# Dense inputs' products, VectorE's one-hot constants and the first weight fold moved in a recommender tower's prologue

## What was changed

The dense rows' weights are repeated by one matmul ahead of `pick_rows(0)` and not ahead of W2's transposes; the dense rows' products and their four drains go behind tile 0's moments. Their inputs lie in other storage. The filler matmul calls are 8, 4 and 6 where they were 8, 4, 2 and 12. VectorE's split of the dense weights stays behind the one-hots of tile 1, and ScalarE's last step of it goes behind `sums(0)`. The first fold goes ahead of the tables' split. The ones of `block_e` are written by ScalarE and not by VectorE; unused cells are zeroed ahead of the bias wait; ScalarE's second zeroing of `block_e` comes earlier. The spread of later ids is issued ahead of W_top2's load.

```diff
...
-        w_dense = acts[0:DC].rearrange("p c b -> p (c b)")[:, 0:N1]
-        w_repeat = acts[0:DC].rearrange("p c b -> p (c b)")[:, N1:N1 + DR]
+        w_dense = odd[0:DC, free_at + TILES * DR:free_at + TILES * DR + N1]
+        w_repeat = odd[0:DC, free_at + TILES * DR + N1:free_at + TILES * DR + N1 + DR]
+        dense_cols = odd[:, free_at:free_at + TILES * DR].bitcast(BF16)
...
         F_SPREAD = F_IDS + 1
-        F_DENSE = F_SPREAD + -(-2 * NX // 4)
-        F_W2T = F_DENSE + 4
+        F_W2T = F_SPREAD + -(-2 * NX // 4)
...
         HALF = 6
-        F_T1 = F_M0 + 2 * HALF + 1
+        F_DENSE = F_M0 + 2 * HALF
+        F_T1 = F_DENSE + 5
         PER_TILE = 2 * HALF + C1 + 1
...
         N_FOLD, N_FOLD_T, N_FOLD_CROSS = 35, 16, 17
-        WARM_UP = (8, 4, 2, 12)
+        WARM_UP = (8, 4, 6)
...
                 sp.dma_start(gram[N_AU:G1, 1, :], rows[G0:GT * T0, :]).then_inc(gram_in, 16)
+                if k + 2 < TILES:
+                    spread_ids(sp, k + 2, ids_rest[:, k * NX * P:(k + 1) * NX * P])
                 if k == 0:
...
                     sp.dma_start(wt2[:], w_top2.rearrange("(c p) n -> p c n", p=P)).then_inc(wt2_in, 16)
-                if k + 2 < TILES:
-                    spread_ids(sp, k + 2, ids_rest[:, k * NX * P:(k + 1) * NX * P])
...
             nc.gpsimd.iota(row_i[:, CH:], pattern=[[1, MORE]], base=XP * CH, channel_multiplier=MORE).then_inc(row_ready, 1)
+            nc.gpsimd.memset(ones_col[:], 1.0).then_inc(one_ready, 1)
...
-                at, step = (T0 * RW + R1) * 2, RW * 2
+                at, step = 0, 2 * DR
...
+                nc.vector.memset(view(dense_cols, at + 9 * DC, [step, TILES], [1, DC]), 0.0).then_inc(dense_parts, 1)
...
             def dense_weights_left():
...
+            def cells_unused():
+                for row, n, f0 in ((R_AA, GA, 0), (R_UU, GA, GA), (R_TT, GT, T0)):
+                    nc.vector.memset(view(cin, f0 * RW + row, [RW, n], [1, n_pairs(n)]), 0.0).then_inc(no_cells, 1)
+                nc.vector.memset(view(cin, R_ONE, [RW, NF]), 0.0).then_inc(no_cells, 1)
...
                 view(w1_raw, GA * NF, [1, GA], [NF, GA]), w1_ready)
+            cells_unused()
             dve.wait_ge(b_in, 32)
...
-            def cells_unused():
...
             def fold(row, n, f0, groups, l0, nl, x0, xi, xl):
...
             def fold_weights():
-                dve.wait_ge(drained, F_CIN_A)
-                fold(*FOLD_AA_U)
                 dve.wait_ge(drained, F_CIN_U)
...
-            def ones_row(tile):
-                at = tile * 2 * UB * RS + R_ONE
-                nc.vector.memset(view(pairs[:].rearrange("p u b r -> p (u b r)"), at, [RS, 2 * UB]),
-                                 1.0).then_inc(init_ready, 1)
-            def ones(tile):
-                dve.wait_ge(odd_zeroed if tile else zeroed, UNITS // 2)
-                blocks = block_e[:, 2 * tile:2 * tile + 2].rearrange("p u b q f -> p (u b q f)")
-                for q in range(Q):
-                    nc.vector.memset(view(blocks[q * K:(q + 1) * K], q * QS, [Q * QS, 2 * UB], [QS - 1, 2]),
-                                     1.0).then_inc(init_ready, 1)
-                ones_row(tile)
-                dve.wait_ge(init_ready, (tile + 1) * N_INIT)
+            def ones_row(u, n):
+                nc.vector.memset(view(pairs_flat[u], R_ONE, [RS, n * UB]), 1.0).then_inc(init_ready, 1)
...
             def split_tables():
...
                     dve.wait_ge(consts, N_CONSTS)
-                    dve.wait_ge(drained, F_DENSE)
+                    dve.wait_ge(drained, F_W2T)
                 elif k == 1:
...
                 products_t(k, 0)
+                if k == 1:
+                    dve.wait_ge(ring_full, F_DENSE + 4)
+                    ones_row(3, 1)
                 products_au(k, 1)
...
             one_hot(0)
-            ones(0)
-            cells_unused()
+            ones_row(0, 2)
+            dve.wait_ge(drained, F_CIN_A)
+            fold(*FOLD_AA_U)
             split_tables()
...
+            dve.wait_ge(hot_ready, 2 * N_HOT)
+            ones_row(2, 1)
             dense_weights_left()
-            dve.wait_ge(hot_ready, 2 * N_HOT)
-            ones(1)
             for k in range(1, TILES):
...
-            for n in range(F_SPREAD, F_DENSE):
+            for n in range(F_SPREAD, F_W2T):
                 bank = ring_bank(n)
...
                 mm.then_inc(ring_full, 1)
-            pe.wait_ge(w_dense_in, 16)
-            pe.wait_ge(w_ready, 3)
-            nc.tensor.matmul(h2_bank[0:DR, 0:N1], w_repeat, w_dense, start=True, stop=True).then_inc(w_repeated, 1)
-            pe.wait_ge(dense_parts, N_DENSE)
-            for n in range(4):
-                bank = ring_bank(F_DENSE + n)
-                for i in range(4):
-                    c, k = n // 2, n % 2 * 4 + i
-                    mm = nc.tensor.matmul(bank[0:DR, i * P:(i + 1) * P],
-                                          view(cin_halves, ((T0 + k) * RW + R1) * 2 + c * DR, [1, DR]),
-                                          upper_half(ident[:], (1, P)), start=True, stop=True)
-                mm.then_inc(ring_full, 1)
-            warm_up(WARM_UP[2])
             pe.wait_ge(w2_in, 16)
...
             def pick_rows(k):
...
                     pe.wait_ge(split, N_SPLIT)
...
-                    pe.wait_ge(w_copied, 1)
...
+            def dense_inputs():
+                pe.wait_ge(dense_parts, N_DENSE)
+                for n in range(4):
+                    bank = ring_bank(F_DENSE + n)
+                    for i in range(4):
+                        c, k = n // 2, n % 2 * 4 + i
+                        mm = nc.tensor.matmul(bank[0:DR, i * P:(i + 1) * P],
+                                              view(dense_cols, (2 * k + c) * DR, [1, DR]),
+                                              upper_half(ident[:], (1, P)), start=True, stop=True)
+                    mm.then_inc(ring_full, 1)
             def sums(k):
...
+            pe.wait_ge(w_dense_in, 16)
+            pe.wait_ge(w_ready, 3)
+            nc.tensor.matmul(h2_bank[0:DR, 0:N1], w_repeat, w_dense, start=True, stop=True).then_inc(w_repeated, 1)
             pick_rows(0)
...
             cubic_weights()
-            pe.wait_ge(init_ready, N_INIT)
+            pe.wait_ge(init_ready, 1)
+            pe.wait_ge(ones_ready, Q)
             moments(0, 0)
             moments(0, 1)
+            dense_inputs()
             pick_rows(1)
             sums(0)
-            warm_up(WARM_UP[3], ring_bank(F_T1)[:, 0:P])
-            pe.wait_ge(init_ready, 2 * N_INIT)
+            warm_up(WARM_UP[2], ring_bank(F_T1)[:, 0:P])
+            pe.wait_ge(init_ready, 2)
+            pe.wait_ge(ones_ready, 2 * Q)
             pe.wait_ge(mlp_in, 16 * 4)
...
                 layer1(k - 1)
+                if k == 1:
+                    pe.wait_ge(init_ready, 3)
                 moments(k, 1)
...
+            def ones(tile):
+                act.wait_ge(odd_zeroed if tile else zeroed, UNITS // 2)
+                act.wait_ge(one_ready, 1)
+                blocks = block_e[:, 2 * tile:2 * tile + 2].rearrange("p u b q f -> p (u b q f)")
+                for q in range(Q):
+                    lanes = slice(q * K, (q + 1) * K)
+                    nc.scalar.activation(view(blocks[lanes], q * QS, [Q * QS, 2 * UB], [QS - 1, 2]),
+                                         view(ones_col[lanes], 0, [0, 2 * UB], [0, 2]), ACT.Copy).then_inc(ones_ready, 1)
             zero_blocks(2)
             drain(F_IDS, ids_t[:], NX * TILES, P)
-            for n in range(F_SPREAD, F_DENSE):
+            zero_blocks(3)
+            for n in range(F_SPREAD, F_W2T):
                 at = (n - F_SPREAD) * 4 * P
...
                 drain(n, ids_first[:, at:at + cols], XP, cols)
-            act.wait_ge(w_repeated, 1)
-            nc.scalar.activation(w_words[0], h2_bank[0:DR, 0:N1], ACT.Copy).then_inc(w_copied, 1)
-            for n in range(4):
-                drain(F_DENSE + n, dense_t[:, n // 2, n % 2 * 4 * P:(n % 2 + 1) * 4 * P], DR, 4 * P)
             for n in range(F_W2T, F_GW):
...
                 drain(F_CIN + n, view(cin, f0 * RW + R1, [RW, fields], [1, cols]), P, fields * cols)
-            zero_blocks(3)
+            ones(0)
+            ones(1)
+            act.wait_ge(w_repeated, 1)
+            nc.scalar.activation(w_words[0], h2_bank[0:DR, 0:N1], ACT.Copy).then_inc(w_copied, 1)
...
             def diagonals_au(k, h):
...
                 drain_weights(n)
-            act.wait_ge(init_ready, N_INIT)
             diagonals_au(0, 0)
...
             moments(0, 1)
+            for n in range(4):
+                drain(F_DENSE + n, dense_t[:, n // 2, n % 2 * 4 * P:(n % 2 + 1) * 4 * P], DR, 4 * P)
             last_pick(1)
-            act.wait_ge(w_left, 3)
-            for g in range(2):
-                nc.scalar.activation(dense_w[:, g, :], upper_half(w_words[1 + 2 * g], (1, N1)),
-                                     ACT.Copy).then_inc(w_parts, 1)
```

(33 more changed lines are left out.)

## The program it belongs to

```python
def _cin_layer(x_prev, x0, W, b):
    return jnp.einsum('bik,bjk,hij->bhk', x_prev, x0, W) + b[None, :, None]
x1 = _cin_layer(e, e, W1, b1)            # e: 1024 x 26 x 32, W1: 128 x 26 x 26
x2 = _cin_layer(x1, e, W2, b2)           # W2: 128 x 128 x 26
z = jnp.sum(jnp.concatenate([x1, x2], axis=1), axis=-1)    # 1024 x 256
h = jnp.concatenate([z, dense_ctx], axis=1)                # dense_ctx: 1024 x 16
h = jnp.maximum(h @ W_top1 + b_top1, 0.0)
h = jnp.maximum(h @ W_top2 + b_top2, 0.0)
y = h @ W_top3
```

## The kernel as it stood

| | us |
|---|---|
| time, median of 3 runs | 258.53 (257.02 to 261.24) |
| the profiled execution's own time | 258.64 |
| its span | 256.8 |
| busy: PE / PEld / DVE / ACT / POOL | 251.2 / 244.4 / 209.9 / 170.9 / 159.4 |
| granted clock 0 to 10 / 10 to 15 / 15 to 20 / 20 to 25 us | 1.00 / 0.55 / 0.77 / 1.00 |
| chain that ended last | PE 81%, ACT 16%, issue 1% |
| W2's load (`cubic_w`), issued at 2.31 us | 7.8 to landing |
| VectorE's one-hots of tile 0 | 11.71 to 17.0 |

### Its profile

The page is one execution under the profiler, slowest core; times in us unless marked ns, Lnnn a source line. Parts: engine busy times, 40 slices in busy tenths (PEclk is TensorE's granted clock), DMA queues, the critical chain, the costliest instruction groups (busy, mean ns, idle before and its releaser), DMA issues.

```text
span 256.8 us, 6236 instructions
## 1 busy us (share of the span) xinstructions
PE 251.2 (98%) x2535; PEld 244.4 (95%) x2535; DVE 209.9 (82%) x430; ACT 170.9 (67%) x388; POOL 159.4 (62%) x168
## 2 busy tenths in 40 slices
PE   7999999999999999999999999999999999999995
PEld 7799999999999999999999999999999999999994
DVE  5887899999997999799989997899879996950101
ACT  5476629978767496749674967496749674976402
POOL 4778977777777777777777777777777760000000
PEclk9869999999999999999999999999999999999999
DMA  7681000013610240024112411241015111000000
GB/s 206 205 207 24 10 10 15 15 15 68 128 15 16 45 68 13 15 44 72 14 15 41 73 16 13 40 76 15 15 34 81 13 16 17 14 0 3 13 15 1
DMA packets 17916, 11.04 MB, mean 43 GB/s; under 512 B 6166, under 2 KB 17360, under 8 KB 17760
## 3 DMA queue, kind: packets, MB, share of 16 engines
q1 hardware_dynamic: 11728, 7.95, 11.4%
q0 software_dynamic: 5120, 2.63, 10.0%
q10 hardware_dynamic: 1040, 0.07, 0.3%
HBM read 9.95 MB, written 0.68 MB: 41 GB/s over the span
## 4 chain that ended last, share of the span: by engine, by line
PE 81%; ACT 16%; issue 1%; DVE 0%; POOL 0%; POOLq 0%; DVEq 0%
PE ring L739 36%; PE z_bank L773 11%; ACT block_e L880 10%; PE h_bank L811 6%; PE hot_p L722 5%; ACT block_e L887 4%; PE ring L703 4%; PE ring L798 3%; PE ring L800 3%; PE z_bank L650 3%; PE ring L765 2%; PE ring L722 1%; PE ring L692 1%; PE ring L786 1%; PE ring L669 1%
## 5 line engine op out<-in xcount | busy, mean ns | idle before, releaser
L364 POOL DMA_INDIRECT rows_e<-in_tbl_dram,ids_all x160 | 158.5, 991 | 51.0 <-issue 48.5
L739 PEld LDWEIGHTS ring<-block_e,pairs 128*80 128x80 f32 (+1 forms) x1024 | 95.8, 172 | 1.8 <-ACT block_e L887 1.4
L739 PE MATMUL ring<-block_e,pairs 128*80 128x44 f32 (+1 forms) x1024 | 96.8, 260 | 0.4 <-ACT early L897 0.2
L568 DVE TENSOR_TENSOR pairs<-emb_p,emb_t 128x512 f32<-128x512 f32 (+1 forms) x48 | 63.5, 1355 | 0.3
L773 PE MATMUL z_bank<-early,cubic_w 128*128 128x128 f32 x496 | 57.1, 276 | 0.0
L773 PEld LDWEIGHTS z_bank<-early,cubic_w 128*128 128x128 f32 x496 | 56.1, 192 | 0.1
L897 ACT ACTIVATE early<-ring 128x432 f32<-128x432 f32 x64 | 33.7, 530 | 15.4 <-PE ring L739 14.4
L880 ACT ACTIVATE block_e<-emb_t 32x256 f32<-32x256 f32 x64 | 42.1, 659 | 1.4
L529 DVE TENSOR_SCALAR cin<-cin,row_f 125x768 bf16<-125x768 f32 (+1 forms) x60 | 32.4, 625 | 0.2
L903 ACT ACTIVATE early<-ring 64x160 f32<-64x160 f32 x64 | 19.0, 296 | 17.9 <-PE ring L739 17.5
L568 DVE TENSOR_TENSOR pairs<-hot_p,emb_t 128x800 f32<-128x800 f32 (+1 forms) x32 | 28.2, 932 | 0.3
(11 more groups left out here) (113 smaller groups left out, 280.1 us busy)
## 6 DMA issues: line engine op xcount, KB each, us to landing
rows_e<-in_tbl_dram,ids_all POOLq DMA_INDIRECT x160, 2.4
cin<-gram_rows SPq DMA_DIRECT2D x6, 375.0 KB
cubic_w<-in_L_rec_W_dram SPq DMA_DIRECT2D x1, 1664.0 KB, 7.8
wt<-in_W_top_dram SPq DMA_DIRECT2D x2, 512.0 KB
parts<-in_tbl_dram SPq DMA_DIRECT2D x6, 125.0 KB
gram_rows<-early SPq DMA_DIRECT2D x8, 80.0 KB
gram<-gram_rows SPq DMA_DIRECT2D x8, 56.0 KB
early<-in_L_rec_W_dram SPq DMA_DIRECT2D x1, 338.0 KB, 3.5
```

What stands on the lines that cost most here:

```text
L364: nc.gpsimd.indirect_dma_start(out=rows_e[:, k % 2, f * K:(f + 1) * K], out_offset=None, in_=tables[f], in_offset=bass.IndirectOffsetOnAxi ...
L568: nc.vector.tensor_tensor(dst, in0, in1, ALU.mult).then_inc(pairs_ready, 1)
L739: mm = nc.tensor.matmul(bank[0:rows, to:to + Q * cols], pairs[:, u, b, r0:r0 + rows], view(block_flat[u], b * Q * QS + f0, [QS, Q], [1, co ...
```

## Measured

New time over old: 0.995, so faster.

| | before | changed |
|---|---|---|
| median of 20 executions each, us | 258.57 | 256.79 |
| lowest, us | 256.55 | 255.58 |
| ratio to before, 95% interval | | 0.995 (0.9928 to 0.9973) |
| span of the profiled execution, us | 256.8 | 254.9 |

The ratio is a gain of 1.3 us, with 0.7 to 1.9 us inside its interval; the medians are 1.8 us apart and the two profiled executions 1.9 us. All ratios in this text compare a kernel's fast executions and leave out those more than 1.5% above its fastest (two of the twenty of the changed kernel), while the medians are over all of them.

A forecast was written before the change was run, and what follows sets the result against it. The prediction took TensorE to bound the kernel (81% of the chain of waits), with VectorE limiting tile 1's lead to 2.4 us: 258.5 - 2.4 = 256.1 us, range 253.8 to 258.8.

The forecast's parts named there:

- W2's transposes can start when W2's load lands: Start of TensorE's queue: with other work moved away, W2's transposes start near 10.2 us instead of 14.2.
- the first fold of VectorE wait for ScalarE's drains: VectorE before tile 0: the first fold, now ahead of the split, must wait for ScalarE until near 20 us.
- a gather of tile 1 bound VectorE's start there: Tile 1: the first group's last gather, issued at 54.96 us, lets VectorE begin near 57.4 us, before 58.65.
- tile 1's lead carried to the end unchanged: From tile 1 on: tiles of about 25.7 us each carry the 2.4 us lead to the end.
- A term that came out in part by luck: TensorE before tile 0: it should reach the first pick about 2.8 us early.
- 4.3 us saved: Ahead of W2's transposes: repeat product, dense rows' products and four filler matmuls go, 1.44 + 1.86 + 0.96 us.
- 0.7 us lost: First weight folds on TensorE, 9.04 us at full clock: a low granted clock gives back about 0.7 us.
- 0.7 us for the product that repeats the dense weights: TensorE ahead of the first pick: the repeat product returns at full clock and costs 0.7 us.
- The term that was mis-sized: TensorE ahead of tile 1: dense rows' products give back some 1.0 us, leaving it about 3.1 us early there.
- VectorE set tile 1's start: Tile 1: VectorE can't follow TensorE's 3.1 us lead, so tile 1's moments start about 2.4 us early.
- end tile 0's folds some 1.4 us early: VectorE at tile 0: the first fold ahead of the split ends tile 0's folds only some 1.4 us early.
- The way to slower: Weight folds on TensorE: clock stays at half, adding up to 9.0 us, about 263 us; slower by over 2% 0.04.

## Review

### Why the prediction was right, and where its sum was off

**The main cause.** The kernel gains 0.5% (ratio 0.995, 0.9928 to 0.9973; medians 258.57 and 256.79 us) because tile 1's moments start earlier, and the span is that start plus 187 us in each of eight profiled executions. Between the two kernels' profiles the start went from 69.82 to 67.83 us, by three terms on TensorE's queue. It reached the first pick (the one-hot products of tile 0) 2.56 us earlier. The dense rows' products, at their new place, handed most of that back, and the lead was 0.64 us behind them. Half of the filler, products that nobody reads, gave 1.34 us. The prediction was 256.1 us and no change beyond 2%.

**What of it held.** It said that W2's transposes can start when W2's load lands, near 10.2 us: they started at 10.27. It had the first fold of VectorE wait for ScalarE's drains to about 20 us: it began at 19.75, after 2.56 us of waiting. It had a gather of tile 1 bound VectorE's start there, near 57.4 us: 56.91, behind a wait of 1.59 us for it. And it had tile 1's lead carried to the end unchanged, as it was.

**A term that came out in part by luck.** The prediction had TensorE reach the first pick about 2.8 us early, and it was 2.56. Its parts were 4.3 us saved, 0.7 us lost because the products of W1 and W2 would run at the low clock, and 0.7 us for the product that repeats the dense weights. Measured on the chain of waits, the transposes started 4.0 us earlier, the products of W1 and W2 ran at full clock (9.04 us in both kernels), 0.35 us was lost ahead of them, and the repeat product took 1.01 us. A clock loss put too high and a product and a head start put too favourably partly cancel.

**The term that was mis-sized.** The prediction took "some 1.0 us for the dense rows' products" ahead of tile 1, their plain matmul time. They cost 1.77 us. Four ring banks have to be free for them, and ScalarE was still draining tile 0's last moments, so the last four products waited (0.65 us of idle time by the profile). With the products left out of the changed kernel, the second pick began at 54.87 us, right behind tile 0's moments, where it began at 56.66, which confirms the 1.8 us. So TensorE stood at tile 1 about 2.0 us early, not 3.1.

**Which side was last.** The prediction let VectorE set tile 1's start, 2.4 us early. In the changed kernel's profile it was TensorE, 2.0 us early and 0.91 us behind VectorE's products. In other profiled executions it was VectorE: with half the filler alone, TensorE waited 1.42 us for it (ratio to the kernel before 0.9967, 0.9933 to 1.0001), and with the dense products left out 2.29 us (1.0018, 0.9982 to 1.0053, no faster for 1.8 us less work). In the second of these VectorE had waited 1.75 us for tile 1's gathers: from the issue of the first group's last one to VectorE's start it took 3.9 us, and 2.4 us in the changed kernel. With other gathers taken out of their way the kernel without the dense products took 0.9945 (0.9916 to 0.9975), so the gathers had a part in it. The two sides are within about 1 us of each other, so a lead on one alone is worth less than its size.

**Why 1.3 us and not 2.0.** The two profiles are single executions, and the kernel before is not always as late as in its own. Of its 25 recorded executions at a granted clock of 0.998 or more, 18 had spans of 256.0 to 256.8 us, like the profiled 256.8, and seven 254.5 to 255.2. At that clock the changed kernel's median span is 254.7 us against 256.4, a gain of 1.7 us; at 0.992 to 0.993 it is 254.9 against 255.65, only 0.7 us. What divides the executions of one kernel is not known, as each has one profile.

**The filler.** With the whole filler put back into the changed kernel it took 1.0033 of the time before (1.0001 to 1.0066), and tile 1 started at 69.05 us. So without the shorter filler the rest of the change brings nothing that can be measured: the move of the dense products mostly carries them from one busy stretch of TensorE's queue to another. The shorter filler without the rest took 0.9967 (0.9933 to 1.0001), which cannot be told from the whole change either. That the filler is needed for the gain is shown; how much the moves add to it is not.

**The fold.** Put back behind the split, the kernel took 0.9969 of the time before (0.9935 to 1.0004). The first fold ahead of the split isn't seen to do anything. The prediction had it end tile 0's folds some 1.4 us early; tile 0's transposes behind them began 2.1 us early (30.39 us against 32.53).

**The way to slower.** The prediction feared that without filler at the start the clock would stay at half through the products of W1 and W2. It did not: in the changed kernel's profile the granted clock was 0.57 from 10 to 14 us and 1.00 from 14 to 18, where it had been 0.56 and 0.59, and those products took the same 9.04 us.

### What to carry to other kernels

Work moved within one engine's queue gains only what it does not pay at its new place: price it there with the waits it meets (here free PSUM banks that another engine still drains), not by its plain duration. Before a queue is shortened, look how far behind the second-latest input of the same stage is, and count the time from the end of that input to the start behind it (here 0.25 us). Here it was 0.9 us less that, and gathers that let VectorE begin 1.3 us later in another execution used it up. Filler in front of a stage is on the path as soon as the stage's other inputs come early, and taking some of it out can be worth as much as all the moves beside it.

### What the runs showed of the hardware

GpSimd's gathers, at 1.25 us from start to start in the undisturbed stretches, stretch beside VectorE's split of the tables and its weight folds (fp32, from SBUF to SBUF): to 5.5 us in the kernel before during the folds, and in the changed kernel so (timeline):

```profile
25.54 2.88 POOL L368 DMA_INDIRECT rows_e<-in_tbl_dram,ids_all  x1 [0.30 <-issue]
25.97 1.33 DVE L376 TENSOR_TENSOR acts<-cin 128x640 f32<-128x640 f32 x1
...
28.45 2.02 DVE L376 TENSOR_TENSOR cin<-cin 128x144 f32<-128x144 f32 x9
28.73 2.57 POOL L368 DMA_INDIRECT rows_e<-in_tbl_dram,ids_all  x1 [0.30 <-issue]
```

The Trainium skill, "SBUF — State Buffer", section "SBUF: two separate sides", says that VectorE and GpSimd share one pair of ports, that it is an exclusive lock held for a whole instruction, and that a DMA from GpSimd's queue then waits for its descriptors. Of VectorE's instructions it counts only those in a two-port mode, and those with two inputs in SBUF only against a GpSimd operation that reads SBUF. The stretched gathers here agree with such a lock; no run took the folds away to show it. Not every instruction of VectorE from SBUF to SBUF does this: beside the one-hots of 11.71 to 17.1 us in the changed kernel the gathers kept their 1.25 us.

The granted clock's drop near 10 us is not there in every execution. The profiles of the kernel before, of the changed kernel and of the one with half the filler alone have it (0.53 to 0.57 from 10 to 14 us), the other five have 1.00 there. In the changed kernel's profile the 26 transposes of W2 took 4.82 us in it; in the profile of the kernel with the whole filler back the clock was 1.00 there, and the same 26 took 3.25 us:

```profile
10.24 3.25 PE L675 MATMUL ring<-ident,cubic_w 128*128 128x128 f32 x26 [0.58 <-DMA cubic_w<-in_L_rec_W_dram]
```

The matmuls ahead of them are the same in both. That execution was nevertheless not ahead for long: it stood 1.47 us early at the first pick (24.36 against 25.83) and 0.13 us early at the second (56.53 against 56.66), since VectorE had waited 2.25 us for tile 0's gathers. Why the clock drops in one execution and not in another stays open.
